# A post-norm transformer chain on one core: VectorE's dequantization order turned by one, relu plane two deep, x in eight pieces, variance sums and banks moved

**Profiler page.** How to read it: one execution, slowest core, us unless ns; L and a number is a source line. 1 busy time by engine, 2 the same in 40 slices (tenths; PEclk the granted TensorE clock), 3 DMA queues, 4 the chain that set the end, 5 groups by cost and what they waited for, 6 DMA issues and landing times.

```text
span 523.9 us, 7456 instructions
## 1 busy us (share of the span) xinstructions
PE 486.5 (93%) x2248; PEld 393.9 (75%) x2248; DVE 374.4 (71%) x701; ACT 291.4 (56%) x539; POOL 284.2 (54%) x261
## 2 busy tenths in 40 slices
PE   2489899899999999999999998998998899999996
PEld 1246678688888888888888886887886788888884
DVE  5979889638897887997979953864368866366433
ACT  6979868555755675766666722625487422333021
POOL 4787756667555765765666755687479310110001
PEclk9999999899999999999999999998999999999998
DMA  7674523414223343442433203530000000000011
GB/s 199 226 238 145 137 73 103 143 40 119 78 85 101 100 112 91 109 119 80 120 99 101 60 0 114 192 128 1 1 0 1 1 1 22 20 21 21 1 41 40
DMA packets 21415, 43.01 MB, mean 82 GB/s; under 512 B 3328, under 2 KB 3456, under 8 KB 21120
## 3 DMA queue, kind: packets, MB, share of 16 engines
q1 hardware_dynamic: 21152, 42.16, 26.6%
q0 software_dynamic: 224, 0.38, 0.3%
HBM read 40.42 MB, written 2.10 MB: 81 GB/s over the span
## 4 chain that ended last, share of the span: by engine, by line
PE 70%; DVE 4%; issue 3%; ACT 2%; POOL 1%; ACTq 0%; DVEq 0%; POOLq 0%
PE bank L1114 63%; PE bank L1278 3%; PE bank L1127 2%; PE bank L1396 1%; ACT prob L1070 1%; PE bank L1136 1%; DVE bn L1601 1%; DVE rmax L1647 0%; ACT pT_hi L887 0%; DVE pT_lo L1453 0%; PE bank L1308 0%; PE bank L1309 0%; ACT eb_hi L887 0%; POOL rstd L870 0%; DVE xs L1449 0%
## 5 line engine op out<-in xcount | busy, mean ns | idle before, releaser
L789 POOL TENSOR_TENSOR wf<-value,scale 128x512 f32<-128x512 f32 x50 | 64.6, 1291 | 72.7 <-DVE value L1485 68.9
L1114 PE MATMUL bank<-x_hi,gu_hi 128*128 128x512 f32 x224 | 89.1, 398 | 0.0
L1114 PE MATMUL bank<-x_lo,gu_hi 128*128 128x512 f32 x224 | 87.8, 392 | 0.0
L1114 PE MATMUL bank<-x_hi,gu_lo 128*128 128x512 f32 x224 | 87.7, 392 | 0.0
L870 POOL TENSOR_TENSOR rstd<-veps,neg_half 128x1 f32<-128x1 f32 x24 | 13.2, 551 | 106.5 <-issue 105.1
L895 ACT ACTIVATE bank<-code 128x512 f32<-128x512 int32 x124 | 68.6, 585 | 0.0
L1449 DVE TENSOR_TENSOR xs<-bank,xs 128x512 f32<-128x512 f32 x56 | 38.5, 688 | 26.2 <-PE bank L1114 25.8
L1463 DVE SCALAR_TENSOR_TENSOR low<-bent,bank 128x512 f32<-128x512 f32 x62 | 42.4, 683 | 14.7 <-ACT bank L895 6.4
L1114 PEld LDWEIGHTS bank<-x_hi,gu_lo 128*128 128x128 f32 x224 | 42.3, 189 | 9.0
L1114 PEld LDWEIGHTS bank<-x_hi,gu_hi 128*128 128x128 f32 x224 | 42.6, 190 | 7.9
L1114 PEld LDWEIGHTS bank<-x_lo,gu_hi 128*128 128x128 f32 x224 | 42.4, 189 | 8.0
(11 more groups left out here) (225 smaller groups left out, 1174.4 us busy)
## 6 DMA issues: line engine op xcount, KB each, us to landing
code<-codes SPq DMA_DIRECT2D x62, 256.0 KB, 2.7
scale<-scales SPq DMA_DIRECT2D x100, 128.0 KB, 3.0
xs<-xT SPq DMA_DIRECT2D x2, 1024.0 KB, 6.3
ea_raw<-ex_A SPq DMA_DIRECT2D x1, 2048.0 KB, 9.9
eb_raw<-ex_B SPq DMA_DIRECT2D x1, 2048.0 KB, 8.7
out<-rows SPq DMA_DIRECT2D x8, 256.0 KB, 2.0
bgu_raw<-loB_gu SPq DMA_DIRECT2D x1, 896.0 KB, 5.6
wqkv_raw<-w_qkv SPq DMA_DIRECT2D x1, 768.0 KB, 4.4
```

The lines of the kernel that those rows point to most:

```text
L789: pool.tensor_tensor(w, v, scale[:, i % RING_CODES, :], ALU.mult).then_inc(scaled_done, 1)
L1114: last = nc.tensor.matmul(ps, a, b, start=start and i == 0 and n == 0, stop=stop and i == len(terms) - 1 and n == 2)
```

**Starting point.**

- median of 3 runs: 526.01 us (523.2 to 526.26)
- the profiled execution: 525.68 us, span 523.9 us
- TensorE busy: 486.5 us, 93%
- VectorE busy: 374.4 us, 71%
- ScalarE busy: 291.4 us, 56%
- GpSimd busy: 284.2 us, 54%

**Reference program.**

```python
W  = (NF4[codes].reshape(O, I // 64, 64) * scales[:, :, None]).reshape(O, I)
lin = lambda x, W, A, B: x @ W.T + (x @ A.T) @ B.T
attn = (lin(x, Wq, ..) + lin(x, Wk, ..) + lin(x, Wv, ..)) / 3.0
x1 = x + lin(attn, Wo, ..)                                   # 512 -> 512
d = lin(silu(lin(x1, Wg, ..)) * lin(x1, Wu, ..), Wd, ..)     # 512 -> 1792 -> 512
x = layernorm(x + x1 + d)
x = layernorm(x + ffn(x))       # one 512x512 NF4 weight with a rank-64 addition
x = layernorm(x + attention(x)) # one head, 512 tokens per sequence
x = layernorm(x + experts(x))   # top 16 of 64, rank 16
```

**Change tried.** In the first 16 chunks VectorE's order goes from `mid, clip, low (of the next chunk), out` to `mid, out (of the chunk before), clip, low (of the next)`. The relu plane, one bank of PSUM before, has two slots in SBUF there, and the codes four slots in place of three. x is loaded in eight pieces in place of two; five of its splits stand in the front, the other three later. The two matrices of o's low-rank addition are loaded first on GpSimd's queue and have a semaphore of their own. After the front, `low` of d2 and of g3 stand ahead of the split of an earlier down chunk. The variance sums of the second sequence go from GpSimd to VectorE, the last product of the last-but-one down group to bank 6, and `mean:1` ahead of ffn 3.

```diff
-XSPLIT_AFTER = [6, 7, 8, 9, 11, 12, 13, 14]
+XSPLIT_AFTER = [8, 10, 12, 13, 14]
+EXTRA_LOADS = {7: ["x0"], 8: ["x1"], 10: ["x2"], 11: ["x3"], 12: ["x4", "gate_a"], 13: ["gate_b"], 14: ["x5"],
+               17: ["x6"], 18: ["x7", "down"]}
...
-    for j in range(4 * KT):
-        half(CHUNKS[j], 0)
-        if j == 3:
+    for j in range(FRONT):
+        order.append(("mid", CHUNKS[j]))
+        if 2 <= j < KT + 2:
+            order.append(("omerge", j - 2))
+        if j >= 9 and j % 3 == 0:
+            order.append(("acc", j // 3 - 3))
+        if j >= 11 and j % 3 == 2:
+            order.append(("m1", (j - 11) // 3))
+        if j:
+            order.append(("out", CHUNKS[j - 1]))
+        if j == 4:
             order.append(("eyes", 0))
-        half(CHUNKS[j], 1)
+        order += [("clip", CHUNKS[j]), ("low", CHUNKS[j + 1])]
+        if 2 <= j < KT + 2:
+            order.append(("osplit", j - 2))
         if j in XSPLIT_AFTER:
             order.append(("xsplit", XSPLIT_AFTER.index(j)))
-    due.clear()
+    order.append(("out", CHUNKS[FRONT - 1]))
...
-    alone(("g", 0))
-    order.append(("acc", KT - 1))
-    alone(("u", 0), 0)
-    order.append(("bprep", 0))
-    alone(("u", 0), 1)
-    order += [("bprep", 1), ("m1", KT - 1)]
-    alone(("g", 1), 0)
-    order += [("x1", 0), ("x1", 1)]
+    order += [("mid", ("g", 0)), ("xsplit", 5), ("clip", ("g", 0)), ("low", ("u", 0)), ("m1", KT - 2), ("out", ("g", 0)),
+              ("mid", ("u", 0)), ("acc", KT - 1), ("clip", ("u", 0)), ("low", ("g", 1)), ("out", ("u", 0)), ("bprep", 0),
+              ("mid", ("g", 1)), ("clip", ("g", 1)), ("m1", KT - 1), ("bprep", 1), ("x1", 0), ("x1", 1), ("xsplit", 6)]
     alone(("g", 1), 1)
-    order += [("merge", ("g", 0)), ("x1", 2), ("split", ("g", 0)), ("dprep", 0), ("x1", 3), ("merge", ("u", 0))]
+    order += [("merge", ("g", 0)), ("x1", 2), ("split", ("g", 0)), ("xsplit", 7), ("dprep", 0), ("x1", 3),
+              ("merge", ("u", 0))]
...
-    order += [("hsplit", 0), ("silu", 1), ("merge", ("d", 0)), ("split", ("d", 0))]
-    alone(("u", 2), 1)
-    order.append(("h", 1))
+    order += [("hsplit", 0), ("merge", ("d", 0)), ("low", ("d", 2)), ("silu", 1), ("split", ("d", 0)), ("out", ("u", 2)),
+              ("h", 1), ("merge", ("d", 1))]
     alone(("d", 2), 0)
-    order += [("hsplit", 1), ("merge", ("d", 1)), ("silu", 2), ("split", ("d", 1))]
-    half(("d", 2), 1)
+    order += [("hsplit", 1), ("low", ("g", 3)), ("split", ("d", 1)), ("out", ("d", 2)), ("silu", 2)]
+    due += [[2, ("merge", ("d", 2))], [3, ("split", ("d", 2))]]
...
         code = at("code", 0, [P, RING_CODES, 512], I32)
+        code_fourth = at("code_fourth", 128, [P, 512], I32)
+        mid_front = at("mid_front", 130, [P, 2, 512])
...
+        def mid_at(j):
+            return mid_front[:, j % 2, :] if j < FRONT else mid_ps[:, :]
...
-            return bank[7] if gi < len(GROUPS) - 1 else bank[7 - n % 3]
+            if gi == len(GROUPS) - 1:
+                return bank[7 - n % 3]
+            return bank[6] if (gi, n) == (len(GROUPS) - 2, TT - 1) else bank[7]
...
+            pool.dma_start(la_o[:, :], loA_o).then_inc(olora_in, 16)
+            pool.dma_start(lb_o[:, :], loB_o).then_inc(olora_in, 16)
             pool.dma_start(sc_qkv[:, :, :], scales_qkv).then_inc(sqkv_in, 16)
             pool.dma_start(ident[:, :], eye).then_inc(eye_in, 16)
-            pool.dma_start(la_o[:, :], loA_o).then_inc(lora_in, 16)
-            pool.dma_start(lb_o[:, :], loB_o).then_inc(lora_in, 16)
...
-                    partial(i - 1, 0)
                 pe.wait_ge(sum_done, i + 1)
...
                 if i:
-                    partial(i - 1, 1)
-                    partial(i - 1, 2)
+                    pe.wait_ge(m1hi_done, i)
+                    pe.wait_ge(m1lo_done, i)
+                    pe.wait_ge(xhi_done, i)
+                    pe.wait_ge(xlo_done, i)
+                    for r in range(KT - 1):
+                        partial(i - 1, r)
...
+                elif kind == "fold" and item[1] == 1:
...
+                    nc.vector.tensor_tensor(x_sum[:, 1, :], xs[:, 1, 0, :] if o == 1 else x_sum[:, 1, :], xs[:, 1, o, :],
+                                            ALU.add).then_inc(folded[1], 1)
...
+                    nc.vector.tensor_tensor(square[:, 1, 0, :], square[:, 1, 0, :], square[:, 1, o, :], ALU.add)\
+                        .then_inc(folded[1], 1)
```

More of the change, by code:

```diff
@@ L126 @@
 SCALED = [c for c in CHUNKS if c[0] not in "qkv"]
+FRONT = 4 * KT
+RING_FRONT = 4
 RING_CODES = 3
@@ L315 @@
     down:6.0 down:6.1 xa:0.0 down:6.2 xa:0.1 fold:0.1 down:6.3 xa:0.2 fold:0.2 down:6.4 xa:0.3 fold:0.3 down:6.5 xa:1.0
-    down:6.6 xa:1.1 fold:1.1 down:6.7 xa:1.2 xa:1.3 ffn:0 ffn:1 mean:0 fold:1.2 stat:1.0 stat:1.1 fold:1.3 norm:1.0 norm:1.1
-    ffn:2 stat:1.2 stat:1.3 norm:1.2 ffn:3 norm:1.3 ffn:4 mean:1 stat:1.4 turn:1.0 turn:1.1 norm:1.4 ffn:5 stat:1.5
+    down:6.6 xa:1.1 down:6.7 xa:1.2 xa:1.3 fold:1.1 fold:1.2 fold:1.3 ffn:0 ffn:1 mean:0 stat:1.0 stat:1.1 norm:1.0 norm:1.1
+    ffn:2 mean:1 stat:1.2 norm:1.2 ffn:3 stat:1.3 norm:1.3 ffn:4 turn:1.0 stat:1.4 turn:1.1 norm:1.4 ffn:5 stat:1.5
     turn:1.2 turn:1.3 norm:1.5 ffn:6 stat:1.6 ffn:7 norm:1.6 turn:1.4 stat:1.7 turn:1.5 qkv:0.0 qkv:0.1 norm:1.7 turn:1.6 qkv:0.2 turn:1.7 s:0.0 s:0.1 vturn:0 qkv:1.0
@@ L489, in build @@
         hid_ps = bank[6:8]
-        codes_in = [sem(f"codes_in{i}") for i in range(RING_CODES)]
+        codes_in = [sem(f"codes_in{i}") for i in range(RING_FRONT)]
         scale_in = [sem(f"scale_in{i}") for i in range(RING_CODES)]
         sqkv_in = sem("sqkv_in")
-        x_in = sem("x_in")
+        x_in = [sem(f"x_in{n}") for n in range(NB * KT)]
         eye_in = sem("eye_in")
+        olora_in = sem("olora_in")
         lora_in = sem("lora_in")
+        rows_in = sem("rows_in")
         lorad_in = sem("lorad_in")
@@ L555, in build @@
         square_done = sem("square_done")
-        folded = sem("folded")
+        folded = [sem(f"folded{b}") for b in range(NB)]
         mean_ready = sem("mean_ready")
@@ L609, in build, with code_slot, code_uses, code_before @@
         LAST = ("mix", TT - 1)
+        def code_slot(j):
+            return j % RING_FRONT if j < FRONT else (j - FRONT) % RING_CODES
+        def code_uses(j):
+            return sum(code_slot(m) == code_slot(j) for m in range(j + 1))
+        def code_before(j):
+            return max(m for m in range(j) if code_slot(m) == code_slot(j))
+        def code_at(j):
+            return code_fourth[:, :] if code_slot(j) == RING_CODES else code[:, code_slot(j), :]
+        def mid_at(j):
+            return mid_front[:, j % 2, :] if j < FRONT else mid_ps[:, :]
         def split_no(c):
@@ L703, in _, with load_code, load_scale @@
         def _(sp):
[L705 to L711, removed]
+            def load_code(j):
+                sp.dma_start(code_at(j), codes[j]).then_inc(codes_in[code_slot(j)], 16)
+            def load_scale(c):
+                i = SCALED.index(c)
+                if i >= RING_CODES:
+                    sp.wait_ge(scaled_done, CHUNKS.index(SCALED[i - RING_CODES]) + 1)
+                src = scales[i].unsqueeze(1).to_broadcast([2, QB, 512])
+                for g in range(2):
+                    sp.dma_start(scale[g * QB:(g + 1) * QB, i % RING_CODES, :],
+                                 src[g]).then_inc(scale_in[i % RING_CODES], 16)
@@ new lines, in load_extra @@
+            def load_extra(name):
+                if name[0] == "x":
+                    n = int(name[1:])
+                    b, k = n // KT, n % KT
+                    sp.dma_start(xs[:, b, k, :], xT[:, k, b * SEQ:(b + 1) * SEQ]).then_inc(x_in[n], 16)
+                elif name == "gate_a":
+                    sp.dma_start(low_rows[:, 1:6], stack_low).then_inc(rows_in, 16)
+                    sp.dma_start(agu_raw[:, :, :], loA_gu).then_inc(agu_in, 16)
+                elif name == "gate_b":
@@ L712, in _ @@
                     sp.dma_start(bgu_raw[:, :], loB_gu).then_inc(bgu_in, 16)
[L713 to L716, removed]
+                else:
                     sp.dma_start(la_d[:, :], loA_d).then_inc(lorad_in, 16)
                     sp.dma_start(lb_d[:, :, :], loB_d).then_inc(lorad_in, 16)
-                    sp.dma_start(low_rows[:, 1:6], stack_low).then_inc(lorad_in, 16)
+            load_code(0)
@@ L720, in _ @@
+            for k in range(KT - 1):
+                load_code(k + 1)
+                load_scale(("o", k))
+            for j, c in enumerate(CHUNKS):
+                if j < RING_FRONT:
+                    continue
+                for name in EXTRA_LOADS.get(j, []):
+                    load_extra(name)
                 if c == ("g", 3):
@@ L723, in _ @@
                     sp.dma_start(lb_f[:, :], loB_f).then_inc(loraf_in, 16)
[L724 to L727, removed]
-                if c in SCALED:
[L729 to L736, removed]
+                sp.wait_ge(mid_done, code_before(j) + 1)
```

(71 more changed lines are left out.)

**Predicted.** VectorE was taken to set the pace in the front, with TensorE nearly full from about 70 us. Gains of 5.5 us (front), 3 us (early low of d2) and 3.5 us (tail) sum to 12 us, so 514 us, range 507 to 523.

**Effect.** New time over old: 0.9952, so close to no change.

| | before | after |
|---|---|---|
| median of 20 runs | 525.28 us (521.88 to 527.42) | 522.32 us (521.09 to 523.78) |
| ratio after to before | | 0.9952 (0.9935 to 0.9970) |
| profiled execution, its span | 525.68 us, 523.9 us | 523.52 us, 521.7 us |

The account below looks back on a forecast made before the run.

Parts of the forecast that it names:

- the front: First 16 chunks, paced by VectorE: 73 instructions at 0.60 us each take 43.8 us against 52; 5.5 us gain claimed.
- the late splits of x: Way to a slower kernel: splits behind g0's stall TensorE before the fifth x1 product; 528 us, slower by over 1% 0.08.
- the rest: Everything behind the front: early low of d2, 3 us, and the tail, 3.5 us; together put at 6.5 us.
- ScalarE will be the limit in places: In the front, four planes per chunk beside its splits limit ScalarE; a reason to take 5.5 of 8 us.
- The folds: In the slower case, they hold up VectorE's layernorm statistics, giving the front's gain back; ends at 528 us.
- The early low of d2: Ends the 2.2 us wait for an earlier down merge and most of the reduced clock behind it: 3 us.
- The tail: Bank 6 and sums on VectorE remove most of 2.1 and 1.5 us waits, part of 1.7 us clock loss: 3.5 us.

**Why the prediction failed.**

I forecast 12 us less; the measured gain is 3 us. Two costs of about 5 us each took the rest back. The main cause, which the forecast did not see, is the relu plane. Moved from PSUM to SBUF, it makes two of VectorE's four instructions per chunk (mid and clip) read two operands from SBUF, and whenever one of these meets an instruction of GpSimd, the one that began later waits for the other. With the plane alone put back into PSUM the kernel took 517.2 us, 1.65% less than before. The second cost is the late splits of x: with the last two pieces alone loaded and split earlier it took 517.4 us. With both repaired it took 513.0 us; that this is close to the 514 us forecast is luck, as the front was then worth 3.3 us in place of 5.5 and the rest 9.5 us in place of 6.5.

- *The front gets 5.5 us shorter, since 73 instructions go at 0.60 us each once clip no longer waits behind mid.* This is the step that failed. The wait did go, but the 0.60 us was read from instructions with one operand in PSUM and was then used for instructions that the change gives two in SBUF. Of the 32 in the first 16 chunks, 18 began while GpSimd was at work and took 0.93 to 1.55 us; all 32 together took 7.2 us longer than at 0.68 us each. GpSimd's scale products went from 1.04 to 1.42 us on average. The last value of the 16th chunk came at 58.1 us, 2 us behind the old 56.1; in the execution with the early splits, whose codes came sooner, it came at 56.0 us. So the front gained next to nothing up to there, where 5.5 us were forecast. In the kernel before, with nothing changed but the plane's place, the last value came at 64.1 us and the kernel took 532.4 us. With the new front and the plane in PSUM it came at 51.8 and 52.8 us in two runs, so this much of the front does give 3.3 to 4.4 us; at the end, with the early splits, the whole front is worth 3.3 us.
- The 5.5 us were too much for the turned order in any case. From 4.75 to 56.12 us VectorE of the kernel before lost 7.5 us against one start every 0.60 us, and its waits of clip behind mid make only 1.8 us of that, nine times 0.20 us; the other chunks had another instruction between the two. The largest of the other losses were waits for ScalarE's rounded parts (1.73 and 1.19 us) and for TensorE (0.94 us), as here:

```profile
31.73 0.69 DVE L1453 TENSOR_TENSOR wq_lo<-bank,wq_hi 128x512 fp32r<-128x512 f32 x1 [1.73 <-ACT wq_hi L887]
```

- The trace of before had the warning. In its tail four of VectorE's rests of x, both operands in SBUF, took 1.03 to 1.18 us where GpSimd's sums were running, while the additions with a PSUM operand between them took 0.68 us. I read no row with two SBUF operands.

```profile
334.76 1.18 DVE L1453 TENSOR_TENSOR xa_lo<-xs,xa_hi 128x512 fp32r<-128x512 f32 x1
```

- Who waits is plain in the rows. In the first 16 chunks of the kernel after and of the kernel before with only the plane moved, all 37 mids and clips that began during a GpSimd instruction ended 0.54 to 0.56 us after its end; the other 27 took 0.67 to 0.69 us. A GpSimd instruction that began during one of them took 0.28 to 0.47 us more than alone, the others no more than 0.03 us. The Trainium skill, page "SBUF — State Buffer", section "SBUF: two separate sides", says that VectorE and GpSimd share one pair of ports, and that a VectorE instruction with two SBUF inputs contends there with a GpSimd instruction that reads SBUF. The trace agrees on which instructions suffer (0.93 to 1.55 us with two SBUF inputs behind a GpSimd instruction, 0.68 us with one). The same section of the Trainium skill also says that whoever comes first holds the pair for the whole instruction and the other blocks. The trace agrees here too, by the 0.54 to 0.56 us and the 0.67 to 0.69 us above.
- *ScalarE will be the limit in places.* With two slots in SBUF mid waited for the relu plane only once, 0.33 us. With the plane in one PSUM bank 14 of the 16 mids began late because the relu had only just ended, 2.5 us in all. So the second slot, which is why the plane went to SBUF, had 2.5 us to give, and its place cost more than it gave.
- *The late splits of x stall TensorE before the fifth x1 product.* I named this as the way to a slower kernel, with the right mechanism, but the sum had nothing for it: the second step that failed. It happened: the rest of the eighth piece, behind that of g0 on GpSimd, ended at 78.96 us, TensorE stood idle for 2.7 us, and its granted clock was 0.83 over the next 10 us (matmuls 0.43 us apart for a while, the 1.2 GHz level, then 0.23 us again). The folds, named beside it, held nothing up: from 346 to 362 us TensorE was full.
- *The early low of d2 gives 3 us.* It gave about 4 us, by the difference of two runs (the new rest with the old front, and the tail's part alone) whose intervals just meet: the 2.2 us wait went, and the granted clock from 101 to 106 us is 1.00, where it was 0.66.
- *The tail gives 3.5 us.* Right in kind, too small: the tail's part alone took 5.4 us off. From 346 to 362 us TensorE is now full at clock 1.00; I had counted only a part of each wait and of the lower clock, and all of them went.

So the sum hid two errors that pull apart: the front was put at a gain of 5.5 us and was a loss of about 7 us, the rest was put at 6.5 us and gave 9.5 us. With the old front and the new rest the kernel took 516.7 us, less than with the whole change.

**What to carry to other kernels.**

Before a tile goes from PSUM to SBUF to get a second slot, count the SBUF operands of every VectorE instruction that reads it: with two of them, and GpSimd at work, take the duration from a row of that very kind (0.93 to 1.55 us here), not from the engine's usual one (0.68 us). Ask also which of the two engines will begin first, as the other waits. The wait that this change added ahead of a full TensorE cost twice, 2.7 us idle and some 1.7 us by the lower clock behind it; if the order of the items shows such a wait, it belongs in the sum. When a change has many parts and little comes of it, run it with each half undone: here the halves were worth 9.5 us less and 7 us more.

**What the runs showed of the hardware.**

VectorE and GpSimd did not slow each other evenly: each time they met, one waited for the end of the other's instruction and the other kept its time. In the kernel after a GpSimd instruction begun at 52.49 us took 1.26 us, as it does alone; clip, begun at 52.75 us, took 1.55 us and ended 0.55 us after it. At 33.23 us clip came first and took 0.67 us; the product begun at 33.39 us took 1.42 us in place of 1.04. Means hide this: clip 678 to 853 ns in one order of instructions and 1236 ns in the other, mid 690 to 872 or 925 ns, GpSimd's products 1041 to 1418 ns. The order matters because it decides who comes first. With the order of before and the plane in SBUF, mid at 49.35 us came first (0.67 us), the product begun at 49.51 us waited for it, and clip, right behind mid at 50.13 us, waited for the product and took 1.35 us.

In the tail of the kernel after, VectorE's sums of two SBUF operands took 0.68 us each, while GpSimd was nearly idle (0.23 of 5 us from 345 to 350 us): two SBUF operands by themselves cost nothing there.
